# Cross-attention with two key sets: the two parts of the row maxima carried by one transfer

### What does this kernel compute?

```python
end_pos = seq - NUM_VIP                      # 128 - 136 = -8
enc, vip = ctx[:, :end_pos, :], ctx[:, end_pos:, :]
q  = heads(x @ Wq.T)
k, v   = heads(enc @ Wk.T), heads(enc @ Wv.T)
kv, vv = heads(vip @ Wk_vip.T), heads(vip @ Wv_vip.T)
out     = merge(softmax(q @ k.T / sqrt(36)) @ v)
vip_out = merge(softmax(q @ kv.T / sqrt(36)) @ vv)
return out @ Wo.T + vip_out @ Wo_vip.T + x
```

### What does the change do?

The two parts already lie on adjoining partitions (64 to 127 of `rows`) and go to adjoining rows of `q_pack` in the same order. They get one name, and one transfer of 64 rows of 1 KB is issued once both are written. The number of transfers that the waits count is set from 2 to 1.

```diff
         nm_hi, nm_lo = rows[64:96].bitcast(F32R), rows[96:128].bitcast(F32R)
+        nm_both = rows[64:128].bitcast(F32R)
...
-        MAXES = 2
+        MAXES = 1
...
                 sp.wait_ge(nmhi_rdy, u + 1)
-                sp.dma_start(words(q_pack[MAXROW:MAXROW + 2, b, :, :]), words(nm_hi)).then_inc(max_in[b], 16)
                 sp.wait_ge(nmlo_rdy, u + 1)
-                sp.dma_start(words(q_pack[MAXROW + 2:MAXROW + 4, b, :, :]), words(nm_lo)).then_inc(max_in[b], 16)
+                sp.dma_start(words(q_pack[MAXROW:MAXROW + 4, b, :, :]), words(nm_both)).then_inc(max_in[b], 16)
```

### What did one profiled run look like?

One profiled execution on the slowest core, in us unless ns is written; L12 is line 12 of the kernel. 1 busy time (PEld: TensorE's weight loads), 2 busy tenths in 40 slices (PEclk: granted clock), 3 DMA queues, 4 the chain that ended last, 5 costly groups with the idle time before them and its releaser, 6 DMA issues.

```text
span 517.0 us, 10967 instructions
## 1 busy us (share of the span) xinstructions
PE 477.2 (92%) x3460; PEld 448.9 (87%) x3460; DVE 354.3 (69%) x746; ACT 291.9 (56%) x586; POOL 287.8 (56%) x249
## 2 busy tenths in 40 slices
PE   6999988999999899989898999999898999996797
PEld 5485676998999899989898999989898999896687
DVE  0445357877878686869595968778686869596673
ACT  0412375847566575838483838475665748473730
POOL 2372493756657392928373757557483938371521
PEclk9979989999999999999999999999999999999699
DMA  8995265456565656565655656565655555546223
GB/s 250 356 291 143 75 193 147 130 152 184 149 190 147 162 161 163 157 156 155 164 164 136 182 146 175 154 182 143 170 164 154 160 146 175 150 118 167 75 49 137
DMA packets 34826, 83.65 MB, mean 162 GB/s; under 512 B 4874, under 2 KB 20974, under 8 KB 34038
## 3 DMA queue, kind: packets, MB, share of 16 engines
q1 hardware_dynamic: 34806, 83.40, 58.0%
HBM read 30.68 MB, written 9.44 MB: 78 GB/s over the span
## 4 chain that ended last, share of the span: by engine, by line
PE 55%; SPq 16%; DMA 11%; DVE 6%; issue 5%; ACT 3%; POOL 2%; DVEq 0%; ACTq 0%; POOLq 0%
PE q_bank L521 20%; PE o_bank L671 13%; PE v_bank L581 8%; SPq L336 7%; DMA q_pack<-rows 7%; PE s_bank L569 5%; PE q_bank L540 4%; SPq L338 3%; DMA raw_q<-in_wq_rest 2%; SPq L325 2%; SPq L344 2%; PE o_bank L605 2%; DVE o_raw L1196 1%; DMA q_pack<-q_lo 1%; PE v_bank L796 1%
## 5 line engine op out<-in xcount | busy, mean ns | idle before, releaser
L891 POOL TENSOR_TENSOR p_lo<-p_raw,p_hi 128x512 fp32r<-128x512 f32 x128 | 164.3, 1294 | 158.8 <-ACT p_hi L1017 155.0
L521 PE MATMUL q_bank<-x_hi,wq_hi 128*117 128x256 f32 (+1 forms) x400 | 115.4, 290 | 0.8 <-DVE wq_lo L1386 0.4
L521 PE MATMUL q_bank<-x_hi,wq_lo 128*117 128x256 f32 (+1 forms) x400 | 110.5, 285 | 0.0
L1026 ACT COPY o_raw<-v_bank 46x512 f32<-46x512 f32 x128 | 72.7, 579 | 62.8 <-PE v_bank L581 62.3
L1196 DVE TENSOR_TENSOR o_raw<-v_bank,o_raw 36x512 f32<-36x512 f32 x128 | 88.6, 693 | 16.9 <-ACT o_raw L1026 13.5
L1183 DVE TENSOR_REDUCE neg_max<-q_bank 128x3 f32<-128x360 f32 (+1 forms) x160 | 88.6, 554 | 13.5 <-PE q_bank L540 9.3
L1016 ACT ACTIVATE p_raw<-s_bank 128x512 f32<-128x512 f32 x128 | 76.6, 598 | 34.0 <-PE s_bank L569 27.0
L521 PE MATMUL q_bank<-x_lo,wq_hi 128*117 128x256 f32 (+1 forms) x320 | 91.3, 285 | 0.0
L671 PE MATMUL o_bank<-wo_hi,ot_hi 128*128 128x288 f32 x300 | 90.7, 302 | 0.6 <-DVE ot_hi L1263 0.6
L671 PE MATMUL o_bank<-wo_lo,ot_hi 128*128 128x288 f32 x300 | 87.0, 296 | 0.0
L1017 ACT ACTIVATE p_hi<-s_bank 128x512 fp32r<-128x512 f32 x128 | 76.0, 594 | 0.0
(11 more groups left out here) (154 smaller groups left out, 903.8 us busy)
## 6 DMA issues: line engine op xcount, KB each, us to landing
q_pack<-q_hi SPq DMA_DIRECT2D x48, 360.0 KB
x_raw<-in_xt SPq DMA_DIRECT2D x16, 640.0 KB, 6.8
resid<-in_x SPq DMA_DIRECT2D x16, 576.0 KB, 4.6
q_pack<-q_lo SPq DMA_DIRECT2D x48, 180.0 KB
out<-resid SPq DMA_DIRECT2D x15, 576.0 KB, 5.5
o_all<-o_raw SPq DMA_DIRECT2D x64, 128.0 KB, 2.6
o_all<-o_raw SPq DMA_DIRECT2D x48, 64.0 KB
raw_a<-in_wk SPq DMA_DIRECT2D x4, 288.0 KB, 4.6
```

Of the source, the lines that this page charges most:

```text
L521: mm = pe.matmul(bank[0:m, 0:TOK], w[0:k, kk, at:at + m], x[0:k, kk, :], start=(n == 0), stop=(n == len(terms) - 1))
L891: nc.gpsimd.tensor_tensor(p_lo[:, k % RING], p_raw[:, k % RING], p_hi[:, k % RING], ALU.subtract).then_inc(plo_rdy, 1)
L1026: nc.scalar.copy(o_raw[:, 2 * k:2 * k + 2, :], v_bank[k % 2][0:KEPT]).then_inc(kept, 1)
```

### How long did it take before?

| what | value |
|---|---|
| time, median of 3 runs (range) | 516.85 us (515.02 to 517.22) |
| profiled execution: its time, its span | 518.78 us, 517.0 us |
| TensorE matmuls (PE) busy | 477.2 us, 92% of the span |
| VectorE (DVE) busy | 354.3 us, 69% |
| ScalarE (ACT) busy | 291.9 us, 56% |
| GpSimd (POOL) busy | 287.8 us, 56% |
| chain that ended last | PE 55%, SPq 16%, DMA 11%, DVE 6%, issue 5% |
| share of DMA engines busy, 276 to 278 us and 278 to 280 us | 0.60 and 0.38 |
| TensorE's granted clock, 262 to 314 us | 1.00 of full speed |

### What was expected?

Bound: SyncE's back-to-back issues, with the maxima last and TensorE's scores waiting for both. Saving 0.7 us per unit times 15 gives 10 us at most, taken as 8 after landing losses and gains: likeliest 508.9 us, range 500 to 517.

### Faster or slower?

New time over old: 0.970, so faster.

The changed kernel took 501.52 us (median of 4 runs, 499.96 to 504.70) against 517.04 us (median of 4, 515.02 to 520.24): ratio 0.970, 95% interval 0.963 to 0.978, or about 15.5 us less.

What follows compares the result with a forecast made beforehand.

Steps and rivals of the forecast that it cites:

- The direction and the place: Whole kernel: faster by over 0.5% at 0.70, through an earlier landing of the maxima that TensorE's score matmuls wait for.
- the bound of the loop: TensorE's score matmuls wait for both maxima transfers, issued last by SyncE; idle 19.1 us, about 1.3 us in 15 units.
- The wait for the low part ahead of the one issue: SyncE's new wait before the merged transfer: costs little, as VectorE finishes the low part about when SyncE gets there.
- 0.7 us a unit for an issue less: SyncE's issues of the maxima: one of 64 rows costs about 2.1 us instead of 2.8; times 15, 10 us at most.
- The spread over the DMA engines: Landing, 4.4 us behind the issue's end: may shorten if one larger transfer spreads better over engines only 40 to 60% busy.
- The far side: 64 rows queue behind one engine's backlog, high rows land last: 0.4 us more per unit, 523 us; slower by over 0.5%: 0.10.

Runs made afterwards that it cites:

- 32 rows alone: The changed kernel, but from the third unit on its one transfer carries only the high part's 32 rows and scores use a stale low part: 500.74 us, ratio 0.964.

### Why the time fell, and by twice what was forecast

**The cause.** In every unit, TensorE started the scores only when the row maxima had landed, and the low part's transfer stood one issue behind the high part's in SyncE's queue. With one transfer, SyncE's time for the issues of the maxima fell from 2.96 to 1.47 us, and the last of the maxima landed 5.69 us after the start of the first issue instead of 7.24 us. TensorE's idle time before the score matmuls fell from 19.1 to 2.0 us, a unit from 27.55 to 26.57 us, and the time from 517.0 to 501.5 us. With a transfer of only 64 bytes put in the high part's place, ahead of the 64 rows, the kernel took 515.8 us and the maxima landed after 7.14 us. So it was the issue that cost the time, not the data that it moved.

**The direction and the place were right.** The prediction took the wait for the maxima as the bound of the loop, and at most 19.1 us as what it could give back. The measured 15.5 us lie under that bound, and most of the idle time there is gone. The wait for the low part ahead of the one issue, which was to cost little, cost SyncE 1.6 us in all between 80 and 440 us.

**The size was wrong at one term.** The prediction counted 0.7 us a unit for an issue less. It took the 1.64 and 1.20 us of the two issues as 0.7 us of fixed work each and the rest as waiting for room behind the packs, and gave the merged issue all of that waiting: 2.1 us. The merged issue took 1.47 us. The next transfer, a gathering one behind the maxima, took 1.52 us instead of 0.62 us at the median. So about 0.9 us a unit of SyncE's time did not vanish but moved behind the transfer that TensorE waits for. The softmax sums, with three transfers between, were indeed issued just 0.7 us earlier, as counted for SyncE as a whole; the maxima gained 1.5 us of issue time, twice that. The sum should have had 1.5 us a unit, which times 15 is over the 19.1 us of idle time, so the idle time is the cap; 15.5 us came, where the prediction had 10 us at most and took 8.

**The landing follows the end of the last issue.** From there the last of the maxima took 4.36 us in the kernel before, 4.22 us with the one transfer of 64 rows, 3.96 us with 64 rows behind 64 bytes, 3.84 us with 64 rows behind one row of 512 bytes, and 3.85 us with 32 rows alone. From the start of the last issue the same five kernels show 4.49 to 5.69 us, because that issue itself took 0.66 to 1.47 us. The kernel in which ScalarE issued the high part falls out of this, with about 6.1 us, and why is open.

**Why not all 19 us.** Of the idle time before the scores 2.0 us stayed, and TensorE's other waits from 60 us to the end rose from 10.1 to 11.4 us. All its waits together fell from 29.2 to 13.4 us, 15.8 us less, which is close to the 15.5 us.

**How little slack the rest has.** Other paths leave SyncE's queue behind the maxima. The softmax sums feed a reciprocal on VectorE, ahead of the low part of the next queries. With one row of 512 bytes issued between maxima and sums, the scores waited 0.3 us in all, but the kernel took 519.4 us, with 10.2 us of waiting for that low part. With the row behind the sums it took 513.8 us, and ScalarE waited 11.7 us for the last gathered outputs, against 2.3 us without it. The merge brought these paths forward too, the sums by 0.7 us; the prediction named only the maxima. In the kernel before they were not the bound: there TensorE has no wait for the queries' low part, and fetching the sums early gave 522.2 us.

**The spread over the DMA engines.** The prediction left room for a gain if one larger transfer spread better. It does spread: a transfer of 32 rows leaves 3 landing records, one of 64 rows 5. The Trainium skill, "DMA: Bandwidth & Descriptors", section "Why a DMA increments its semaphore by 16 and not by 1", says that a copy runs on the largest number of engines up to 16 that divides, on both sides, the size of the first dimension longer than one, and that the rest of the 16 counts is written at once. By that, 32 rows into 2 rows would use 2 engines and 64 into 4 would use 4; with one record for each engine and one for the rest, the 3 and 5 records agree. It gained little. Behind the packs the landing came 4.22 instead of 4.36 us after the end of the last issue, 0.14 us of the 1.55. In the first unit, where the DMA engines were idle just before (busy share 0.00 from 52 to 54 us in the kernel before), the two transfers landed 3.09 and 4.66 us after the first issue and the single one 4.24 us; from the end of the last issue that is 3.2 and 3.6 us, so there the single one was the slower.

**The far side.** The prediction's way to a slower kernel was that the high rows start 1.6 us later and the 64 rows then land last. They landed 0.14 us later from the start of their own issue (5.69 less 5.55 us), and 1.55 us earlier in all.

**The clock** went from 0.977 to 0.990 in the two profiled executions, but it isn't the cause: an execution of the changed kernel at 0.978 spanned 502.9 us, still 14.1 us under the 517.0 us of the kernel before at 0.977.

### What carries over to other kernels?

Where a queue issues a run of transfers and another engine waits for the last of a group, price a transfer by how much earlier the last issue of the group can end, not by its fixed cost: here that was 1.5 us, while the queue as a whole gained 0.7 us, because the rest of the wait moved to the transfer behind the group. Then look at what else is issued behind the group. One small transfer more took back 12 to 18 us in each of three places here, so the slack of each path out of the queue has to be read before one is added.

### What did the runs show of the hardware that was not expected?

- The time of an issue had little to do with its bytes. Behind the packs, 64 bytes in two pieces took 1.84 us at the median (0.65 us in the first unit, where no packs are under way), 64 rows of 1 KB took 1.47 us, and a single row of 512 bytes 2.2 to 2.7 us in most units. That single row left 16 landing records, the two pieces 3. In the same place, ahead of the maxima, the transfer that left more records was the dearer to issue.
- The time of an issue depended on where it stood. The same row of 512 bytes took 2.52 us (median) right behind the packs, 1.43 us behind the 64 rows, and 0.60 us with four more transfers between; and the 64 rows took 1.47 us right behind the packs but 0.66 us behind that row. That this is waiting for room in the DMA engines' queues fits these numbers, but no run shows the queues themselves.
- Issuing one of the two transfers from ScalarE did not relieve the other. The ScalarE issue took 0.62 us, but in its one trace the last landing came 7.65 us after the start of SyncE's issue instead of 5.55 us, and the kernel was 1.2% slower. The Trainium skill, "DMA: Bandwidth & Descriptors", section "Issuing engines are not separate DMA queues", says that transfers run on the same 16 DMA engines and interleave whoever issues them; that agrees with a delay, but no run here shows where the 2.1 us arose.
